# Splitting the last chunk of a first stage in two, moving 2 of 7 normalisations to GpSimd, and reordering the start of the expert stage

### What does this kernel compute?

```python
xl = layernorm(x)
q = tanh(xl @ Wq + bq); k = xl @ Wk + bk             # 25 columns each
w = sum(q[src] * k[dst], axis=1) / 5                 # 106250 edges and 6250 self loops
alpha = softmax of w over the edges of one dst
x = x + segment_sum(alpha * xl[src], dst)
xn = layernorm(layernorm(x)) * gamma + beta
logits = xn @ Wr + br                                # 8 experts, the best 2 of a row are used
x = x + sum over both of weight * (gelu(xn @ W1[e] + b1[e]) @ W2[e] + b2[e])
```

### What does the change do?

It has three parts. (1) From the third chunk on, GpSimd normalises the last 2 tiles of each chunk, VectorE the first 5; TensorE waits for the one or the other (`s_xp` is new), and `statistics_0` of a later chunk waits for GpSimd, since it writes the same statistics buffer. (2) The last chunk's products, biases, exp/ln/exp, tanh, keys and row stores go in two pieces, of 4 and of 3 tiles; the second piece has the bank `pb[6]`, which is free once the item list has been taken from it (`s_code`). ScalarE spreads the keys after the tanh part of a piece and no longer before it. (3) At the turn, VectorE's `meta` of the first early block stands ahead of the last `add_sums`; GpSimd issues `gather_early(1)` before its `iota`, and the `iota` waits for TensorE's last sums only; TensorE's `early_hidden(1)` is cut in half, with the first half ahead of `positions`.

```diff
+POOL_FROM = 2
+POOL_TILES = 2
+SPLIT = 4
+PIECES = [(c * CH, (c + 1) * CH) for c in range(NCH - 1)] + [(NT - CH, NT - CH + SPLIT), (NT - CH + SPLIT, NT)]
+NP = len(PIECES)
...
+        def made(i):
+
+            t0, t1 = PIECES[i]
+            c, u = t0 // CH, t0 % CH
+            bank = pb[2 + c % 2] if u == 0 else pb[6]
+            return bank[:, 0:(t1 - t0) * 2 * S].rearrange("p (u s) -> p u s", s=2 * S)
...
-            def store_rows(c):
-                sp.wait_ge(s_q, c + 1)
+            def store_rows(i):
+                t0, t1 = PIECES[i]
+                sp.wait_ge(s_q, i + 1)
                 for rows_of, lo in halves:
-                    sp.dma_start(x_tiles(rows_dram, lo + c * HCH, CH), acc[rows_of, c * CH:(c + 1) * CH, :]).then_inc(s_rw, 16)
+                    sp.dma_start(x_tiles(rows_dram, lo + t0 * HP, t1 - t0), acc[rows_of, t0:t1, :]).then_inc(s_rw, 16)
...
-            for c in range(ITEMS_AFTER, NCH):
+            for c in range(ITEMS_AFTER, NP):
...
-            g.wait_ge(s_rw, 32 * NCH)
+            for c in range(POOL_FROM, NCH):
+                g.wait_ge(s_rs, c + 1)
+                for u in range(CH - POOL_TILES, CH):
+                    t = c * CH + u
+                    g.tensor_scalar(acc[:, t, 0:D], acc[:, t, 0:D], mv[:, c % 2, u, 0:1], rstd[:, c % 2, u:u + 1],
+                                    ALU.subtract, ALU.mult).then_inc(s_xp, 1)
+            g.wait_ge(s_rw, 32 * NP)
...
             gather_early(0)
             for k in range(2):
                 g.dma_start(ybuf[:, k, :], W2[0:1, k * P:(k + 1) * P, :].rearrange("o p d -> p (o d)")).then_inc(b_sc[k], 16)
-            g.wait_ge(s_acc, n_items + 2)
+            gather_early(1)
+            g.wait_ge(s_pv, n_items + XSLOTS)
             g.sem_inc(tk_g, 1)
             g.iota(lnone[:, :].rearrange("p (a b) -> p a b", b=2), [[0, FCOLS // 2], [P, 2]], base=XN_BASE + 1, channel_multiplier=1,
                    allow_small_or_imprecise_dtypes=True).then_inc(b_ln, 1)
-            gather_early(1)
...
+                if c >= POOL_FROM + 2:
+                    v.wait_ge(s_xp, (c - 1 - POOL_FROM) * POOL_TILES)
...
-                for u in range(CH):
+                for u in range(CH if c < POOL_FROM else CH - POOL_TILES):
...
+            def add_biases(i):
+
+                t0, t1 = PIECES[i]
+                n = t1 - t0
+                v.wait_ge(s_qk, t1)
+                v.tensor_tensor(qz[:, t0:t1, :], made(i)[:, :, 0:S],
+                                bqk[:, 0:S].unsqueeze(1).to_broadcast([P, n, S]), ALU.add).then_inc(s_z, 1)
+                v.tensor_tensor(krow[:, t0:t1, :], made(i)[:, :, S:2 * S],
+                                bqk[:, S:2 * S].unsqueeze(1).to_broadcast([P, n, S]), ALU.add).then_inc(s_kr, 1)
+                v.wait_ge(s_z, i + 1)
+                v.tensor_scalar(qz[:, t0:t1, :], qz[:, t0:t1, :], 40.0, None, ALU.min).then_inc(s_qks, 1)
...
             tanh_0(4)
             add_biases(6)
             tanh_0(5)
+            add_biases(7)
             tanh_0(6)
-            v.wait_ge(s_kr, NCH)
-            v.wait_ge(s_q, NCH)
+            tanh_0(7)
+            v.wait_ge(s_kr, NP)
+            v.wait_ge(s_q, NP)
...
+            def meta(ready):
+
+                v.wait_ge(b_rl, ready)
+                v.tensor_copy(metaA[:, :, :], xrows[:, :, D:MROW]).then_inc(b_meta, 1)
+
+            meta(32)
             add_sums(1, tiles, 1, v.to_reg(n_items + XSLOTS), v.to_reg(n_items + 1))
...
-            meta(32)
             finished(NCH - 1, last=True)
...
+            def exp_0(i):
+                t0, t1 = PIECES[i]
+                a.wait_ge(s_qks, i + 1)
+                nc.scalar.activation(qz[:, t0:t1, :], qz[:, t0:t1, :], ACT.Exp, scale=2.0).then_inc(s_e2, 1)
...
+                nc.scalar.copy(k4[:, c % 2, u:u + t1 - t0, :, 0:S],
+                               made(i)[:, :, S:2 * S].unsqueeze(2).to_broadcast([P, t1 - t0, G, S])).then_inc(s_k4, 1)
...
             inverse_0(NCH - 2)
-            bands_0(NCH - 1)
-            exp_0(NCH - 1)
-            inverse_0(NCH - 1)
+            exp_0(NP - 2)
+            inverse_0(NP - 2)
+            bands_0(NP - 2)
+            exp_0(NP - 1)
+            inverse_0(NP - 1)
+            bands_0(NP - 1)
...
-                pe.wait_ge(s_xl, t + 1)
+                c, u = t // CH, t % CH
+                if c < POOL_FROM:
+                    pe.wait_ge(s_xl, t + 1)
+                elif u < CH - POOL_TILES:
+                    pe.wait_ge(s_xl, t + 1 - (c - POOL_FROM) * POOL_TILES)
+                else:
+                    pe.wait_ge(s_xp, (c - POOL_FROM) * POOL_TILES + u - (CH - POOL_TILES) + 1)
...
+                bank, v0 = pb[2 + c % 2], u
+                if c == NCH - 1 and u >= SPLIT:
+                    bank, v0 = pb[6], u - SPLIT
+                    pe.wait_ge(s_code, 1)
...
                 for h in range(2):
-                    last = mm(pb[2 + c % 2][:, u * 2 * S:(u + 1) * 2 * S], xlT[:, t % 2, h, :], wqk[:, h, :],
+                    last = mm(bank[:, v0 * 2 * S:(v0 + 1) * 2 * S], xlT[:, t % 2, h, :], wqk[:, h, :],
...
-                pe.wait_ge(s_k4, c + 1)
+                pe.wait_ge(s_k4, c + 1 if c < NCH - 1 else NP)
...
-            def hidden(banks, b, copied, reuse=None):
+            def hidden(banks, b, copied, reuse=None, part=range(4)):
                 pe.wait_ge(b_xe, copied)
-                for m in range(4):
+                for m in part:
...
             pe.sem_inc(tk_p, 1)
             early_outputs(0)
             finished(NCH - 1)
+            early_hidden(1, range(2))
             positions(NCH - 1)
-            early_hidden(1)
+            early_hidden(1, range(2, 4))
             products(NCH - 1)
             early_x(2)
             early_outputs(1)
```

More of the change, by code:

```diff
@@ L276, in build @@
         s_v0 = sem("s_v0"); s_grp = sem("s_grp"); s_grpb = sem("s_grpb"); s_iw = sem("s_iw"); s_ir = sem("s_ir")
-        s_st = sem("s_st"); s_mv = sem("s_mv"); s_ln = sem("s_ln"); s_rs = sem("s_rs"); s_xl = sem("s_xl")
+        s_st = sem("s_st"); s_mv = sem("s_mv"); s_ln = sem("s_ln"); s_rs = sem("s_rs"); s_xl = sem("s_xl"); s_xp = sem("s_xp")
         s_tp = sem("s_tp"); s_kr = sem("s_kr"); s_kb = sem("s_kb"); s_k4 = sem("s_k4"); s_e2 = sem("s_e2"); s_ln2 = sem("s_ln2"); s_r2 = sem("s_r2"); s_ev = sem("s_ev"); s_qk = sem("s_qk"); s_kt = sem("s_kt")
@@ L696, in normalise_0, with tanh_0 @@
                                     ALU.subtract, ALU.mult).then_inc(s_xl, 1)
[L698 to L714, removed]
+            def add_biases(i):
[8 more added lines that the diff above has]
+                v.tensor_scalar(qz[:, t0:t1, :], qz[:, t0:t1, :], 40.0, None, ALU.min).then_inc(s_qks, 1)
+            def tanh_0(i):
+                t0, t1 = PIECES[i]
+                v.wait_ge(s_r2, i + 1)
+                v.tensor_scalar(acc[:, t0:t1, W1COLS:ROW], qz[:, t0:t1, :], -2.0, 1.0, ALU.mult, ALU.add).then_inc(s_q, 1)
             def windows():
@@ L1134, in _ @@
             v.sem_inc(tk_v, 1)
-            def meta(ready):
-                v.wait_ge(b_rl, ready)
-                v.tensor_copy(metaA[:, :, :], xrows[:, :, D:MROW]).then_inc(b_meta, 1)
             def rows_of_block(i):
@@ L1277, in inverse_std, with inverse_0, bands_0 @@
                 nc.scalar.activation(rstd[:, c % 2, :], lnv[:, c % 2, :], ACT.Exp, scale=-0.5).then_inc(s_rs, 1)
[L1279 to L1286 removed]
+            def exp_0(i):
+                t0, t1 = PIECES[i]
+                a.wait_ge(s_qks, i + 1)
+                nc.scalar.activation(qz[:, t0:t1, :], qz[:, t0:t1, :], ACT.Exp, scale=2.0).then_inc(s_e2, 1)
+            def inverse_0(i):
+                t0, t1 = PIECES[i]
+                z = qz[:, t0:t1, :]
+                a.wait_ge(s_e2, i + 1)
                 nc.scalar.activation(z, z, ACT.Ln, bias=epsc[:, 2:3]).then_inc(s_ln2, 1)
[L1288 removed]
+                a.wait_ge(s_ln2, i + 1)
                 nc.scalar.activation(z, z, ACT.Exp, scale=-1.0).then_inc(s_r2, 1)
[L1291 to L1292 removed]
+            def bands_0(i):
+                t0, t1 = PIECES[i]
+                c, u = t0 // CH, t0 % CH
+                a.wait_ge(s_kr, i + 1)
                 if c >= 2:
                     a.wait_ge(s_kb, CH * (c - 1))
[L1295 to L1297 removed]
+                nc.scalar.copy(k4[:, c % 2, u:u + t1 - t0, :, 0:S],
+                               made(i)[:, :, S:2 * S].unsqueeze(2).to_broadcast([P, t1 - t0, G, S])).then_inc(s_k4, 1)
             def copy_keys(c):
@@ L1735, in early_x, with early_hidden @@
                 x_transposes(pb[7] if i < EARLY else pb[0], 32 * i + 32)
-            def early_hidden(i):
-                hidden(early_bank, 0, 2 * i + 2, [4 * i + 1, 4 * i + 2])
+            def early_hidden(i, part=range(4)):
+                hidden(early_bank, 0, 2 * i + 2, [4 * i + 1, 4 * i + 2], part)
             def early_outputs(i):
```

13 lines of the change are left out of this document (removed).

### What does the profiler show before the change?

One profiled execution on the slowest core, in us unless ns is written; L12 is line 12 of the kernel. 1 busy time (PEld: TensorE's weight loads), 2 busy tenths in 40 slices (PEclk: granted clock), 3 DMA queues, 4 the chain that ended last, 5 costly groups with the idle time before them and its releaser, 6 DMA issues.

```text
span 2037.5 us, 30902 instructions
## 1 busy us (share of the span) xinstructions
PE 1186.7 (58%) x6718; PEld 784.3 (38%) x6719; DVE 828.9 (41%) x3279; ACT 513.1 (25%) x1477; POOL 1099.7 (54%) x1101
## 2 busy tenths in 40 slices
PE   6714444544445455444544444444444699999997
PEld 6602222312223123122222223122222478888886
DVE  7513333444344534443434434443435553322232
ACT  3411222212212122122221222122221333333332
POOL 2055656464654464645644654546644246676666
PEclk9656556566665666556565666556566799999999
DMA  8554333353433433433434343523334434454454
GB/s 179 129 113 105 102 101 101 103 130 81 103 100 97 122 103 96 119 98 99 104 98 116 100 104 94 136 80 101 102 95 117 123 67 90 91 99 85 90 92 65
DMA packets 155626, 210.23 MB, mean 103 GB/s; under 512 B 59493, under 2 KB 122429, under 8 KB 155398
## 3 DMA queue, kind: packets, MB, share of 16 engines
q0 software_dynamic: 61360, 151.84, 31.5%
q1 hardware_dynamic: 74889, 40.52, 8.1%
q10 hardware_dynamic: 19278, 16.96, 3.5%
HBM read 174.36 MB, written 34.41 MB: 102 GB/s over the span
## 4 chain that ended last, share of the span: by engine, by line
PE 25%; issue 21%; another core or an unknown queue 17%; DVE 16%; DVEq 13%; DMA 4%; ACT 2%; ACTq 2%; POOL 1%; POOLq 0%; SPq 0%
PE pb L1730 7%; PE pb L1722 6%; DVEq L327 5%; DVE acc L931 3%; DVE arena_b L913 3%; DVEq L317 2%; PE pb L1612 2%; DVE nmo L908 2%; PE pb L1664 2%; DMA out_dram<-arena_a,tokB 1%; DMA arena_a<-xn_dram,gidx 1%; DVE nm_all L920 1%; DVEq L931 1%; PE pb L1658 1%
## 5 line engine op out<-in xcount | busy, mean ns | idle before, releaser
L567 POOL DMA_INDIRECT arena_a<-rows_dram,idx x848 | 812.3, 958 | 751.2 <-issue 240.1
L1612 PE MATMUL pb<-arena_a,arena_b 128*64 128x257 f32 x1696 | 373.6, 617 | 0.7 <-ACT arena_b L1378 0.7
L1604 PE MATMUL pb<-ident,arena_b 128*128 128x128 f32 x424 | 104.4, 393 | 319.2 <-ACT arena_b L1372 238.7
L931 DVE SCALAR_TENSOR_TENSOR acc<-acc,alpha,pb 32x257 f32 x424 | 203.4, 480 | 159.2 <-issue 100.2
L1372 ACT ACTIVATE arena_b<-arena_b,nbias 128x512 f32<-128x512 f32 x106 | 76.5, 722 | 753.4 <-DVE nbias L913 612.6
L1612 PEld LDWEIGHTS pb<-arena_a,arena_b 128*64 128x64 f32 x1696 | 177.3, 218 | 153.2 <-issue 149.7
L1588 PE MATMUL pb<-ident,qs 128*128 128x128 f32 x212 | 70.7, 435 | 274.9 <-ACT qs L1363 211.1
L913 DVE CUSTOM_DVE_ANT_0 arena_b<-pb,mask,nmo 128x512 f32<-128x512 f32 x106 | 79.6, 751 | 350.3 <-remote 309.8
L1604 PEld LDWEIGHTS pb<-ident,arena_b 128*128 128x128 f32 x424 | 67.4, 197 | 388.6 <-ACT arena_b L1372 282.5
L611 POOL DMA_INDIRECT out_dram<-arena_a,tokB x104 | 166.3, 1599 | 86.8 <-DVE arena_a L1165 66.1
L1730 PE MATMUL pb<-arena_b,arena_a 128*128 128x256 f32 x832 | 191.0, 383 | 0.6 <-DVE arena_a L1154 0.6
(11 more groups left out here) (235 smaller groups left out, 1227.9 us busy)
## 6 DMA issues: line engine op xcount, KB each, us to landing
arena_a<-rows_dram,idx POOLq DMA_INDIRECT x848
arena_b<-dst_dram SPq DMA_DIRECT2D x210, 64.0 KB
arena_b<-in_L_ffn_W_dram SPq DMA_DIRECT2D x16, 512.0 KB
rows_dram<-acc SPq DMA_DIRECT2D x14, 493.5 KB, 6.0
acc<-in_x_dram SPq DMA_DIRECT2D x13, 448.0 KB, 14.9
xn_dram<-arena_a ACTq DMA_DIRECT2D x6, 910.0 KB
out_dram<-arena_a ACTq DMA_DIRECT2D x12, 448.0 KB
idx<-srccol SPq DMA_DIRECT2D x214, 2.0 KB
```

Of the source, the lines that this page charges most:

```text
L567: g.indirect_dma_start(out=xg[:, (s * 2 + x_) * G + j, :], out_offset=None, in_=rows_dram[:, :], in_offset=bass.IndirectOffsetOnAxis(ap=id ...
L931: ins = v.scalar_tensor_tensor(out=mine, in0=mine, scalar=alpha[rows_of, b:b + 1], in1=sums_bank[b][rows_of, 0:W1COLS], op0=ALU.mult, op1= ...
L1604: last = nc.tensor.transpose(pb[2][:, j * P:(j + 1) * P], sc[:, b, j * P:(j + 1) * P], ident[:, :])
L1612: last = mm(sums_bank[b][HP * x_:HP * x_ + HP, 0:W1COLS], probT[:, b, j * P + HP * x_:j * P + HP * x_ + HP], xg[:, (s * 2 + x_) * G + j, 0 ...
```

### How fast was the old version?

| | |
|---|---|
| median of 3 runs | 2027.5 us (2021.14 to 2033.39) |
| profiled execution, time | 2039.18 us |
| profiled execution, span of the core | 2037.5 us |
| TensorE busy, share of the span | 58% |
| VectorE busy | 41% |
| ScalarE busy | 25% |
| GpSimd busy | 54% |
| granted TensorE clock, mean | 0.683 of full |

### What was predicted before the run?

VectorE and TensorE bound stage one, a late gather the turn, TensorE the expert loop; the item loop stays untouched. Terms 0.5 + 0.5 + 6.3 = 7.3 us off the 2027.5 us median give 2020.2 us, range 2011 to 2030.

### Faster or slower?

The kernel now needs 0.67% less time.

| | median of the runs | beside it, kernel before |
|---|---|---|
| changed kernel | 2009.73 us (2003.96 to 2014.82) | 2025.28 us |
| ratio | 0.9933, 95% interval 0.9911 to 0.9955 | |
| profiled execution | 2010.31 us, span 2007.7 us | 2039.18 us, span 2037.5 us |

I had forecast 2020.2 us. The question of the experiments was therefore whether my three parts were worth 15 us, or 7 us and something else came on top.

A forecast was written before the change was run, and what follows sets the result against it.

The forecast's parts named there:

- Part 1: Stage one, chunks 3 and 4: two tiles on GpSimd bring 1.3 us, halved for contention to 0.5 us.
- over 1 us as a sign of being wrong: Stage one: normalised tiles taking over 1 us each on GpSimd would show the forecast wrong; under 0.5 us, right.
- Rival (b): Stage one: at 1.1 us a GpSimd tile, the port makes the offload -1.3 us; kernel 2022.0 us; chance 0.10.
- Part 2: End of stage one: the last chunk in pieces brings 0.5 us, bounds -0.5 to +1.0.
- Part 3, the gather: Turn: block 1's gather starts 4.4 us earlier, rows land at 1611.5; 4.5 us won, low end 1 us.
- Rival (a): Turn: block 1's gather lands late, queued with expert weights, bringing only 1.0 us; kernel 2023.7 us; chance 0.14.
- under 1.5: Turn: TensorE's idle time behind the first hidden products under 1.5 us would show the forecast right.
- Part 3, the halves: Turn: half of block 1's hidden products fill TensorE's idle time before positions; 1.8 us, from -0.5 to 2.3.
- Rival (d): Turn: halved hidden products keep the clock low through blocks 1 to 3; 34 matmuls eat 7.3 us; 2033.1 us; chance 0.08.
- its collision: Turn: GpSimd's iota still starts near 1608.6 beside VectorE's work; the existing collision is neither won nor lost.
- Rival (c): Stage one: the clock stays high, chunks 5 and 6 win 2.6 us each; kernel 2015.0 us; chance 0.14.
- the first one of the prediction: Item loop, about three quarters of the span: no line of the change is in it, so only its edges can move.

The follow-up runs named there:

- pieces alone: Only the last chunk in two pieces, against the kernel before: 2022.26 us beside 2021.1, ratio 1.0008.
- the halves alone: Only the hidden products of early block 1 cut in halves around the positions, against the kernel before: 2019.89 us, ratio 0.9999.
- part 3 alone: Early meta, early gather and halved hidden products at the turn, stage one as before, against the kernel before: 2016.27 us beside 2023.8, ratio 0.9968.
- without part 1: Changed kernel with VectorE normalising all tiles again: 2016.8 us, 6.1 slower than the changed kernel; ratio 0.9986 to the kernel before.
- without part 3: Changed kernel with the turn's old order: 2018.2 us, ratio 0.9974 to the kernel before.
- without part 2: Changed kernel with the last chunk whole again: 2015.88 us, 5.2 slower than the changed kernel; ratio 0.9975 to the kernel before.

### Why was the prediction right in some of its steps and wrong in its sum?

**Part 1: the net was right, the two terms in it were not.** I had 0.45 us for a tile on GpSimd, and named over 1 us as a sign of being wrong; it is mostly 1.21 to 1.42 us, and 1.63 to 1.89 us in chunk 4 of the four traces at the fast pace, beside VectorE's work on 416 columns. All of it is above even the bound of 1.1 us that I took from a cast four times as wide. The bound failed because I let columns alone set the price. And I had 0.61 us lost on VectorE for each us of GpSimd's work, from a stretch with casts; beside this form it is (2.17 - 1.68) / 2.17 = 0.23 us in the normalisation and nothing in the statistics. That the net came out is luck, since both errors cancel: I had halved the gain of 1.3 us to 0.5 for the loss. The traces at the fast pace say 0.52 us (17.39 - 16.87), and at the slow pace it is 0. VectorE's own rows give the same: by its start in chunk 5 it is 0.51 us ahead, made up of 0.18 us in chunk 3 and 0.58 in chunk 4, less 0.25 us behind that, of which 0.17 is a sum over 208 columns that takes 0.60 us beside GpSimd and 0.43 without. Rival (b) was nearer with the tile and wrong on the contention, and so falls.

The Trainium skill, "SBUF — State Buffer", section "SBUF: two separate sides", has an exclusive lock that blocks the second for the whole instruction, for VectorE in a two-port mode, or with two inputs from SBUF. If this form runs in such a mode, which no row shows, VectorE would by it have lost up to 2.64 us in chunk 3; it lost 0.49. The trace looks more like the lock in another place: before, the `meta` copy of 8 columns took 1.17 us beside the `iota` of 1.11 us, and the same copy takes 0.17 us now that it comes ahead. Even there the copy had started 0.03 us before the `iota`. "GPSIMD Engine Reference", section "3.1 Elementwise — side-by-side cycle accounting", gave 0.38 us a tile as an estimate from its best case; the rows have 1.21 at the least.

**Part 2: right in place, the term half of what it is at the slow pace.** There the last product to the first gather takes 1.1 to 1.2 us less; I had 0.5 and an upper bound of 1.0. The last tanh comes 0.44 us earlier in like executions (90.65 and 91.09; forecast 0.35). What I left out is behind it: the last transfers land 0.6 us sooner after the tanh (8.97 us from tanh to gather, before 9.54), probably since the last store carries 3 tiles and no longer 7, which no run tested. At the fast pace the two groups nearly touch (12.95 to 13.61 against 12.54 to 12.97), about 0.4 us by their means. I can't say why it is less there.

**Part 3, the gather: the term was 1.1 us too large.** I had 4.5 us and it is 3.4 in the one trace that has it alone. The start was right: 0.93 us behind the first transposes, forecast 1606.2 - 1604.85 = 1.35. The landing wasn't. From the start of the gather to the transposes of its rows it took 7.4 us (1582.35 to 1589.78), where I had 4.3 + 1: the transfer engines are full at 379 GB/s at that time, and the rows land 0.8 us after that stretch ends. With four tiles on GpSimd, further up, the full stretch ends 1 us earlier after the first transposes, and the gather takes 6.6 us; the other six traces have 7.3 to 7.5. I had read 311 GB/s in a window before the old gather and added only 1 us for it. Rival (a), a gather that stands behind the loads, fits this, and only its size was too large. So TensorE waits 2.44 us and not under 1.5. What saved the rest is the clock: the outputs take 3.62 us, near the 3.72 forecast, which is 1.5 of the 3.4 us.

**Part 3, the halves: as forecast.** 1.8 us forecast, 55.36 - 53.55 = 1.81 measured, one trace against one; against the others with the old turn it is 1.7 to 2.2. VectorE's wait went, as I had said. Rival (d) didn't come, rather its opposite: block 1's output products take 3.62 us in seven of the eight traces with halves (4.50 us in the first trace of the changed kernel), and 4.74 to 4.82 us in five of the six without; those of blocks 2 and 3 take 3.62 and 3.72 us in all. In that rival's sum 32 matmuls (7.3 / 0.23) would have eaten the 7.3 us, and not 34. Of the `iota` I said that its collision would be neither won nor lost. It was won: VectorE's reciprocal takes 0.20 us, before 1.09, though the `iota` runs over it in both. Before, copy, reciprocal and `iota` ended together at 1609.8 us; so it looks as if the copy stood still and the reciprocal behind it. It didn't set the end here.

**Rival (c)**, that the clock in stage one stays up, is not a thing that the change decides. With either code the clock rises in one execution and not in another, and that moves the first gather by up to 7 us.

**The sum.** 0.5 + 0.5 + 4.5 + 1.8 = 7.3 was the forecast; 0 to 0.5, 0.4 to 1.1, and 4.9 to 5.8 for the turn in most traces (together 5.3 to 7.4) are what the stretches show. Against this the whole kernel measured 15.5, 14.6 and 9.5 us. So some 6 us aren't in the stretches that I had priced. The step that failed is most likely the first one of the prediction, that "only the edges of that loop can move"; its last sentence had named that as the point where it fails as a whole. The five traces that have pieces and GpSimd's tiles together have loops of 1426.3, 1429.1, 1430.4, 1430.5 and 1431.9 us; the nine others 1431.7 to 1451.9, their median 1437.1. The gap of the medians is 6.7 us, about what is missing. But I chose this grouping with most of the traces before me, and another one splits them just as well: the seven with pieces have loops of 1426.3 to 1432.6 us, the seven without 1432.7 to 1451.9, whatever GpSimd does. Against that one speaks that pieces alone didn't measure faster as a whole kernel.

**What stays open** is whether the loop's length depends on code ahead of it, and why. Its work is the same: in the loop VectorE is busy for 606 to 610 us and GpSimd for 784 to 787 in all 14, so the differences are waits. They aren't one stall: between the two first traces the loop's difference is 4 us at the 50th of 106 maxima, 10 at the 66th and 21 at the last. It isn't the arrival: the time from the first gather to the second running maximum is 48.6 to 49.2 us in all 14, and at nearly equal starts (93.64 and 93.88), the halves alone and part 3 alone, with the same stage one, have loops of 1439.3 and 1432.7 us. The length of the programs ahead of the loop differs between the kernels, and so does the place of its instructions in memory; no run varied that alone, so it is a guess. The transfers of instructions during the loop don't support it: there are 77 in one queue in each trace, and in the other 6, or 5 in the three with loops of 1430.5, 1437.1 and 1440.6 us. One trace a kernel is also thin: the same kernel before had 1451.9 and 1434.4. That parts 1 and 2 make the loop shorter as such is therefore not shown; that their own stretches give about 1.6 us at most is.

No version beats the changed kernel: in its own session each one that lacks a part, or has GpSimd do four tiles, measured slower. Just clear of the intervals that is without part 1 and without part 3; without part 2, with part 3 alone and with four tiles it isn't.

### What carries over to other kernels?

Price an offload by a row of the same form of instruction on the same engine, not by columns; where there is none, keep a bound that is a multiple, and the same for what it takes from its neighbour. When an early transfer is moved, ask how full the transfer engines are at its new place, and not at its old one. And check a small change by the length of its stretch between two fixed instructions, at the same TensorE pace: here those agreed to 0.02 us, while the median of the same kernel before moved by 5 us between sessions, and the single parts didn't add up in sign. Read the pace from the distance of matmuls, and not only from the clock column.

### What did the runs show of the hardware?

- The column of the granted clock says 1.00 up to the trace's first clock entry, whatever the level is. In all 14 traces the products' matmuls started 0.213 us apart before that entry, as others did at 0.50, and 0.112 us behind it in the ten where stage one went on. The first rise came at 46.6 to 49.6 us in eight, at 80 to 82 in two and past 151 us in four.
- The subtraction and multiplication of a 128x256 float32 tile takes 0.336 us on VectorE and mostly 1.21 to 1.42 us on GpSimd, up to 1.89 us beside VectorE's work on 416 columns. It slows VectorE's same form by 0.2 us for each us, its statistics not at all.
- A copy of 8 columns on VectorE took 1.17 us when GpSimd's `iota` of 1.11 us started 0.03 us behind it, and 0.17 us otherwise; a reciprocal under the same `iota` took 0.20 us.
- Two indirect gathers of 128 rows each took 7.3 to 7.5 us to land in seven traces, where the transfer engines were full (379 GB/s in one window); the same two, issued 4.8 us later, had taken 4.3 us.
